# Moving the halving of the row weights to ScalarE, and reordering ScalarE, VectorE and GpSimd around it

## The chip, the cores and the metric

The kernel runs on one core of one Trainium2 chip. The metric is the device time of one execution in microseconds (us), the median of several runs. Fewer is better.

## What is computed

Two residual layers on `x` of shape (128, 128, 2048), batch by channel by time.

```python
def _L0_cond_ref(x, weights, condition):
    W = weights[condition]                       # (128, 128, 128), one of 16 per batch row
    return jnp.einsum('bct,bcd->bdt', x, W)

def _L1_cond_ref(u, length, log_dt, C, log_A_real, A_imag, D):
    mask = (jnp.arange(Lq) < length[:, None]).astype(u.dtype)
    u_m = u * mask[:, None, :]
    kernel = _get_kernel(log_dt, C, log_A_real, A_imag, Lq)   # 64 complex states per channel
    y = jnp.fft.irfft(u_f * k_f, n=n)[..., :Lq]               # causal convolution along time
    y = y + u_m * D[:, None]
    return y * mask[:, None, :]

x = x + _L0_cond_ref(x, L0_cond_weights, itok_B_0_15)
x = x + _L1_cond_ref(x, itok_B_8_3872, ...)
```

The first layer mixes channels of one batch row with a matrix chosen by the row's condition. The second is a state space layer: for each channel a convolution along time, masked by the row's length.

## The kernel before

Time is cut into two halves (segments) of 1024 steps. The work falls into three stages on the core, with one stream of instructions written out for each engine, tied by semaphores.

**Stage 1** (to about 409 us) runs the first layer on the first segment for all 128 batch rows, and on the second segment for 4 rows: load a row (SyncE's queue), one fp32 matmul per 512 columns (line 868), a ScalarE copy out of PSUM (`take_row`, 547), a store of the row (551) to the scratch `x1_dram`. ScalarE also picks the row's matrix into `w_sel` (`pick_w`, 530 and 531): a register is loaded with the row's condition and addresses one of 16 matrices of `w_all`. Set-up of the second layer (tables in `table`, `decay`, the mask) runs beside it.

**Stage 2** (about 409 to 1500 us) runs the second layer on segment 0, channel by channel (`k` from 0 to 127, buffers `j = k % 4`), and beside each channel one of the remaining 124 batch rows of the first layer's segment 1. **Stage 3** (from about 1500 us) runs the second layer on segment 1, for the same channels, without rows.

One channel on TensorE (`channels`, 952 to 978): `drive` (matmuls of the turned inputs `u_hi`, `u_lo` with `b_mat`, into `s_bank`); then for each of four chunks `c` of 256 steps an `advance` (936, state of chunk c to chunk c+1, fp32), `from_chunk` (943, 944: the short convolution within the chunk) and `from_state` (948: the part that comes from the state before the chunk). After chunk 0 it turns the next channel's input (`turn`, 881, waits for the load of that channel, `x1_loaded`). In stage 2 it also makes the matrices of channel k+3 (`make_mats`, 892 to 895) after chunk 2, and multiplies a batch row (`row_in_parts`, 909) after chunks 1 and 3.

A product that needs more than one pass of precision is made in parts: a value is rounded to a high part by a ScalarE copy to type fp32r and the low part is whole minus high (VectorE or GpSimd); `split_mm` (897) makes three matmuls of the parts. So each operand has a pair of steps: `halve_e` / `split_e` for the matrix `e_mat` of channel k+3, `keep_u` / `split_u` for the turned input of channel k+1 (two banks), `keep_s` / `split_s` for the states of chunks 1 to 3 of channel k (and the edge state, c = 4, in stage 2; `halve_edge` for the edge, c = 0, in stage 3), `halve_x` / `split_row` for a batch row, and for its matrix a copy and a subtraction on GpSimd (494, 495) from `w_all_hi`, which ScalarE rounds once for all 16 matrices (628).

Order within a channel, per engine:

- ScalarE (`channels`, 632): `halve_edge` (stage 3), `halve_e(k+3)`, `halve_x` x2 (stage 2), `keep_s` 1, `keep_u` 0, `keep_s` 2, `keep_u` 1, `keep_s` 3, `take_row` 0, `keep_b`, `keep_s` 4, `take_row` 1, `store_row`.
- VectorE (`channels`, 822): `split_s` 0 (stage 3), `mats`, `split_e`, `split_s` 1, `split_u` 0, `split_s` 2, `split_u` 1, `keep_k`, `split_s` 3, `take_y` 0, `halve_k`, `split_b`, `split_k`, `take_y` 1.
- GpSimd (`make_e`, 463; `split_row`, 488): the matrix `e_mat` of a channel, then the low parts of a batch row. It works on the matrix of channel k+4 beside the row of k+1.
- SyncE's queue (`channels`, 388): loads and stores, in one fixed order: next row, `store_b`, the three loads of the Toeplitz matrix of channel k+2 (341, which wait in stage 2 for `k_stored`, the landing of the kernel row's store, line 331), the edge and `b_mat` in stage 3, the load of channel k+3 (326, which waits for `x2_stored`, the landing of the store of channel k-1, the same buffer), the edge store (407), `store_kernel` (331), the store of the channel's result (`store_x2`, 345).

Of the kernel before, what the change touches and what calls it, by code (L numbers as in the profile page):

```python
# [28 lines left out]
B, H, T = 128, 128, 2048  # L29
P = 128  # L30
# [39 lines left out]
def s4d_program(nc, x, cond, length, weights, log_dt, c_in, log_a_real, a_imag, d_in, const_in, out):  # L70
# [10 lines left out]
    with ctx:  # L81
# [42 lines left out]
        ck = [sb(f"ck{i}", [P, 2], fp32r) for i in range(SLOTS)]  # L124
# [36 lines left out]
        w_all_hi = sb("w_all_hi", [P, NCOND, P], fp32r)  # L161
# [17 lines left out]
        w_halved = sem("w_halved")  # L179
# [239 lines left out]
        def _(pool):  # L419
# [43 lines left out]
            def make_e(seg, k, j):  # L463

                if not (isinstance(k, int) and k < SLOTS):
                    pool.wait_ge(gen_made, k - 3 if seg == 0 else H)
                    pool.wait_ge(k_made, k - 3 if seg == 0 else H)
                    pool.wait_ge(e_split, k - 3)
                    pool.wait_ge(e_ready, e_before(seg, k))
                if seg == 0:  # L470
                    pool.tensor_copy(ck[j][:, :], ck_all[:, bass.ds(k, 1), :].rearrange("p a n -> p (a n)"))
# [10 lines left out]
            for k in range(SLOTS):  # L482
                if k:
                    pool.wait_ge(e_ready, e_before(0, k))
                make_e(0, k, k)
            pool.wait_ge(w_halved, 1)

            def split_row(m, j):

                i, n = j % 2, m + ROWS_FIRST  # L490
                which = pool.value_load(cond_sb[0:1, bass.ds(n, 1)], min_val=0, max_val=NCOND - 1)
                pool.wait_ge(row_made, n * NQ - NQ)
                whole, half = (a[:, bass.ds(which, 1), :].rearrange("c k d -> c (k d)") for a in (w_all, w_all_hi))
                pool.tensor_copy(w_hi[i][:, :], half)
                pool.tensor_tensor(w_lo[i][:, :], whole, half.bitcast(fp32), ALU.subtract)
                pool.wait_ge(row_halved, m + 1)
                for at in range(0, SEG, PIECE):
# [4 lines left out]
            split_row(0, 0)  # L502

            def channels(g, with_rows):
                for j in range(SLOTS):
                    make_e(0, g * SLOTS + j, j)
                    if with_rows or j < 3:
                        split_row(g * SLOTS + (j - 3), (j + 1) % SLOTS)
# [10 lines left out]
        def _(act):  # L519
# [13 lines left out]
            def halve_x(m, j, q):  # L533
# [5 lines left out]
                ins = nc.scalar.activation(x_hi[i][:, cols], row_x[j][:, cols], ACT.Copy)  # L539
                if q == NQ - 1:  # L540
                    ins.then_inc(row_halved, 1)
# [42 lines left out]
            def halve_e(seg, k, j):  # L584
                act.wait_ge(e_ready, e_before(seg, k) + 3)
                if not (isinstance(k, int) and k < SLOTS):
                    act.wait_ge(y_made, k * NQ - 3 * NQ)
# [439 lines left out]
```

## Time and profile before

| | |
|---|---|
| median of 3 runs | 2332.75 us (2325.25 to 2340.6) |
| the profiled execution | 2340.6 us, its span 2338.8 us |
| TensorE busy | 2172.4 us (93%) |
| VectorE, ScalarE, GpSimd busy | 1555.4, 1453.9, 1228.4 us (67%, 62%, 53%) |
| chain of work that ended last | DMA 56%, SyncE's queue 17%, TensorE 13% |
| bytes moved | 716.27 MB, mean 306 GB/s |

The profiled execution is the slowest of the three runs shown; durations below are its own. Engines are PE (TensorE matmul), PEld (its weight load), DVE (VectorE), ACT (ScalarE), POOL (GpSimd), and a q behind a name is that engine's sequencer, which waits, computes registers and issues DMAs. TensorE is busy almost throughout stages 2 and 3, but matmuls are pipelined and their ends modelled, so a busy share near one is not proof that TensorE sets the pace. The chain of work that ended last goes through transfers for more than half of the span.

### The profile page before, as it was taken

How to read it: one execution, taken by the hardware profiler on the slowest of the kernel's cores; microseconds unless marked ns; L12 is line 12 of the kernel's file. 1: busy time of each engine (PE TensorE's matmuls, PEld its weight loads, DVE VectorE, ACT ScalarE, POOL GpSimd, SP SyncE). 2: the span in 40 equal slices, each digit the busy share in tenths (PEclk: the TensorE clock that was granted, in tenths of full speed). 3: DMA queues.
4: the chain of work that ended last, by engine and by line, in shares of the span. 5: the costliest groups of instructions: out<-in, count | busy, mean ns of one | idle time of the engine just before them, and what ended most of it. 6: DMA issues, size and time to landing. Idle time of an engine off the chain costs nothing.

```text
span 2338.8 us, 62564 instructions
## 1 busy us (share of the span) xinstructions
PE 2172.4 (93%) x15101; PEld 1898.1 (81%) x15101; DVE 1555.4 (67%) x3359; ACT 1453.9 (62%) x4107; POOL 1228.4 (53%) x1987
## 2 busy tenths in 40 slices
PE   6777877999999999999999999899999999999998
PEld 2222225999889999899998889899999999999998
DVE  4999204777767777677776667666666666666665
ACT  4555556677667667667766766555565555555554
POOL 0994504777677677677777666433333333333330
PEclk9999999999999999999999999999999999999999
DMA  8999999999999999999999999788889888889887
GB/s 315 420 413 363 388 373 329 320 315 321 320 322 328 325 329 322 323 330 328 320 323 319 320 324 324 230 262 257 260 267 263 260 258 258 254 256 267 262 261 222
DMA packets 337445, 716.27 MB, mean 306 GB/s; under 512 B 39554, under 2 KB 170884, under 8 KB 337412
## 3 DMA queue, kind: packets, MB, share of 16 engines
q1 hardware_dynamic: 300548, 581.66, 78.4%
q10 hardware_dynamic: 36864, 134.23, 14.1%
q8 instruction: 13, 0.21, 0.0%
q14 instruction: 20, 0.16, 0.0%
HBM read 395.92 MB, written 319.82 MB: 306 GB/s over the span
## 4 chain that ended last, share of the span: by engine, by line
DMA 56%; SPq 17%; PE 13%; issue 7%; ACTq 4%; ACT 4%; DVE 0%; DVEq 0%
DMA out<-decay 31%; DMA k_scratch<-k_rows 21%; SPq L341 9%; PE bank L868 5%; SPq L326 4%; ACTq L530 3%; DMA row_x<-in_x 2%; SPq L407 2%; ACT row_y L547 2%; PE bank L899 2%; PE bank L900 2%; PE bank L901 2%; ACT w_sel L531 1%; PE bank L936 1%; ACTq L551 1%
## 5 line engine op out<-in xcount | busy, mean ns | idle before, releaser
L793 DVE TENSOR_TENSOR u_lo<-bank,u_hi 128x512 fp32r<-128x512 f32 x512 | 354.2, 692 | 256.4 <-ACT u_hi L606 255.0
L499 POOL TENSOR_TENSOR x_lo<-row_x,x_hi 128x256 fp32r<-128x256 f32 x496 | 361.5, 759 | 230.0 <-ACT x_hi L539 230.0
L547 ACT ACTIVATE row_y<-bank 128x512 f32<-128x512 f32 x512 | 301.6, 589 | 215.3 <-PE bank L901 115.3
L805 DVE COPY_PREDICATED decay<-mask,bank 128x512 f32<-128x512 uint8 x512 | 377.9, 738 | 85.6 <-PE bank L901 85.5
L799 DVE TENSOR_TENSOR s_lo<-state,s_hi 128x128 fp32r<-128x128 f32 x768 | 284.6, 371 | 188.4 <-ACT s_hi L618 188.1
L944 PE MATMUL bank<-toep,u_odd 128*128 128x128 f32 x2048 | 393.4, 274 | 0.0
L868 PE MATMUL bank<-row_x,w_sel 128*128 128x512 f32 x528 | 267.8, 636 | 91.7 <-ACT w_sel L531 61.0
L899 PE MATMUL bank<-t_hi,u_hi 128*128 128x256 f32 x1024 | 352.3, 344 | 0.0
L475 POOL TENSOR_TENSOR outer<-par 128x256 f32<-128x256 f32 x512 | 338.5, 682 | 20.5
L472 POOL COPY par<-table 128x71 f32 (+1 forms) x256 | 61.7, 241 | 533.5 <-DVE e_lo L788 517.7
L944 PEld LDWEIGHTS bank<-toep,u_odd 128*128 128x128 f32 x2048 | 313.7, 189 | 0.0
L868 PEld LDWEIGHTS bank<-row_x,w_sel 128*128 128x128 f32 x528 | 94.5, 197 | 262.2 <-ACT row_y L547 152.1
L899 PE MATMUL bank<-e_hi,s_hi 128*128 128x256 f32 x896 | 306.5, 342 | 0.0
L606 ACT ACTIVATE u_hi<-bank 128x512 fp32r<-128x512 f32 x512 | 302.6, 591 | 0.0
L900 PE MATMUL bank<-t_lo,u_hi 128*128 128x256 f32 x1024 | 288.7, 282 | 0.0
L901 PE MATMUL bank<-t_hi,u_lo 128*128 128x256 f32 x1024 | 288.3, 282 | 0.0
L936 PE MATMUL bank<-state,r_mat 128*128 128x128 f32 x1280 | 268.3, 291 | 11.7 <-ACT state L615 9.1
L881 PE MATMUL bank<-eye_r,tile_r 128*128 128x128 f32 x2048 | 225.6, 253 | 47.5 <-DMA decay<-x_scratch 46.1
L615 ACT ACTIVATE state<-bank 128x128 f32<-128x128 f32 x768 | 211.8, 276 | 84.7 <-PE bank L936 82.4
L618 ACT ACTIVATE s_hi<-state 128x128 fp32r<-128x128 f32 x768 | 239.0, 311 | 24.4
L900 PE MATMUL bank<-e_lo,s_hi 128*128 128x256 f32 x896 | 253.2, 283 | 0.0
L901 PE MATMUL bank<-e_hi,s_lo 128*128 128x256 f32 x896 | 252.8, 282 | 0.0
(140 smaller groups left out, 5020.6 us busy)
## 6 DMA issues: line engine op xcount, KB each, us to landing
row_x<-in_x SPq DMA_DIRECT2D x256, 512.0 KB, 7.2
x_scratch<-row_y ACTq DMA_DIRECT2D x256, 512.0 KB, 6.9
decay<-x_scratch SPq DMA_DIRECT2D x256, 512.0 KB, 5.3
out<-decay SPq DMA_DIRECT2D x256, 512.0 KB, 5.4
b_scratch<-b_mat SPq DMA_DIRECT2D x128, 256.0 KB, 7.5
t_hi<-k_scratch SPq DMA_DIRECT2D x256, 128.0 KB, 4.2
t_lo<-k_scratch SPq DMA_DIRECT2D x256, 128.0 KB, 4.1
b_mat<-b_scratch SPq DMA_DIRECT2D x128, 256.0 KB, 3.6
```

Of the source, the lines that this page charges most:

```text
L475: pool.tensor_tensor(outer[:, n, :].rearrange("p (a b) -> p a b", b=LOW), par[j][:, p0:p0 + LOW].unsqueeze(2).to_broadcast([P, LOW, LOW]), ...
L499: last = pool.tensor_tensor(x_lo[i][:, cols], row_x[j][:, cols], x_hi[i][:, cols].bitcast(fp32), ALU.subtract)
L547: nc.scalar.activation(row_y[j][:, q * BANK:(q + 1) * BANK], from_bank[:, :], ACT.Copy).then_inc(row_taken, 1)
L606: nc.scalar.activation(u_hi[j % 2][:, 4 * q:4 * q + 4, :], blocks, ACT.Copy).then_inc(u_half, 1)
L793: v.tensor_tensor(u_lo[j % 2][:, blocks, :], t_bank[q][:, :].rearrange("s (k b) -> s k b", b=B), u_hi[j % 2][:, blocks, :].bitcast(fp32), ...
L805: v.copy_predicated(tile[j][:, cols], mask[:, seg * SEG + q * BANK:seg * SEG + (q + 1) * BANK], y_bank[q][:, :]).then_inc(y_taken, 1)
L868: mm(to_bank[:, :], w_sel[j][:, :], row_x[j][:, q * BANK:(q + 1) * BANK], start=True, stop=True).then_inc(row_made, 1)
L899: mm(to, w_hi, m_hi, start=start, stop=False, skip_group_check=True)
L900: mm(to, w_hi, m_lo, start=False, stop=False, skip_group_check=True)
L901: return mm(to, w_lo, m_hi, start=False, stop=stop, skip_group_check=True)
L936: mm(s_bank[j % 2][:, c * P:(c + 1) * P], r_mat[j][:, :], whole[:, :], start=False, stop=True, skip_group_check=True).then_inc(s_made, 1)
L944: mm(y[:, P:CHUNK], u_odd[i][:, c, :], toep[j][:, P - 1::-1], start=False, stop=True, skip_group_check=True)
```

## The change

The rounded copy of all 16 matrices, `w_all_hi`, goes. In its place ScalarE makes, for each batch row of stage 2, two 128 x 128 copies (`halve_w`): the matrix into `w_sel` and its rounded form into `w_hi`, behind a register load of the row's condition (`condition_of`). GpSimd's `split_row` loses its register load, its wait for TensorE and the copy to `w_hi`, and keeps the subtractions. It now runs for row k'-2 behind the matrix of channel k', where it ran for row k'-3; `make_e` no longer waits for `gen_made`, `k_made` and `e_split` but for `y_made` (all products of channel k'-4), and `ck` has two buffers. `halve_e` loses its own wait for `y_made`.

The order within a channel becomes:

- ScalarE: `halve_x` x2 and `condition_of` (stage 2), `halve_edge` (stage 3), `keep_s` 1, `halve_w` (stage 2), `keep_s` 2, `halve_e(k+3)`, `keep_u` 0, `keep_u` 1, `keep_s` 3, the rest as before.
- VectorE: `split_s` 0 (stage 3), `split_s` 1, `mats`, `split_s` 2, `split_e`, `split_u` 0, `split_u` 1, `split_s` 3, `keep_k`, `take_y` 0, the rest as before.

```diff
@@ make_e (GpSimd)
-                    pool.wait_ge(gen_made, k - 3 if seg == 0 else H)
-                    pool.wait_ge(k_made, k - 3 if seg == 0 else H)
-                    pool.wait_ge(e_split, k - 3)
+                    pool.wait_ge(y_made, k * NQ - 3 * NQ)
                     pool.wait_ge(e_ready, e_before(seg, k))
                 if seg == 0:
-                    pool.tensor_copy(ck[j][:, :], ck_all[:, bass.ds(k, 1), :].rearrange("p a n -> p (a n)"))
+                    pool.tensor_copy(ck[j % 2][:, :], ck_all[:, bass.ds(k, 1), :].rearrange("p a n -> p (a n)"))
@@ first matrices (GpSimd)
+                if k == 2:
+                    pool.wait_ge(gen_made, 1)
+                if k == 3:
+                    pool.wait_ge(gen_made, 2)
                 make_e(0, k, k)
-            pool.wait_ge(w_halved, 1)
@@ split_row (GpSimd)
-                i, n = j % 2, m + ROWS_FIRST
-                which = pool.value_load(cond_sb[0:1, bass.ds(n, 1)], min_val=0, max_val=NCOND - 1)
-                pool.wait_ge(row_made, n * NQ - NQ)
-                whole, half = (a[:, bass.ds(which, 1), :].rearrange("c k d -> c (k d)") for a in (w_all, w_all_hi))
-                pool.tensor_copy(w_hi[i][:, :], half)
-                pool.tensor_tensor(w_lo[i][:, :], whole, half.bitcast(fp32), ALU.subtract)
+                i = j % 2
                 pool.wait_ge(row_halved, m + 1)
+                pool.tensor_tensor(w_lo[i][:, :], w_sel[j][:, :], w_hi[i][:, :].bitcast(fp32), ALU.subtract)
...
-            split_row(0, 0)
+            for m in range(2):
+                split_row(m, m)
...
-                    if with_rows or j < 3:
-                        split_row(g * SLOTS + (j - 3), (j + 1) % SLOTS)
+                    if with_rows or j < 2:
+                        split_row(g * SLOTS + (j - 2), (j + 2) % SLOTS)
@@ ScalarE
+            def condition_of(m):
+                return act.value_load(cond_sb[0:1, bass.ds(m + ROWS_FIRST, 1)], min_val=0, max_val=NCOND - 1)
+            def halve_w(m, j, which):
+                w = w_all[:, bass.ds(which, 1), :].rearrange("c k d -> c (k d)")
+                nc.scalar.activation(w_sel[j][:, :], w, ACT.Copy)
+                nc.scalar.activation(w_hi[j % 2][:, :], w, ACT.Copy).then_inc(row_halved, 1)
...
             def halve_e(seg, k, j):
                 act.wait_ge(e_ready, e_before(seg, k) + 3)
-                if not (isinstance(k, int) and k < SLOTS):
-                    act.wait_ge(y_made, k * NQ - 3 * NQ)
...
-            nc.scalar.activation(w_all_hi[:, :, :], w_all[:, :, :], ACT.Copy).then_inc(w_halved, 1)
             for q in range(NQ):
                 halve_x(0, 0, q)
+            halve_w(0, 0, condition_of(0))
@@ channels (ScalarE)
-                    if seg == 1:
-                        halve_edge(k, j, g)
-                    if third:
-                        halve_e(third[0], k + 3, j3)
                     if next_row:
                         for q in range(NQ):
                             halve_x(k + 1, j1, q)
+                        which = condition_of(k + 1)
+                    if seg == 1:
+                        halve_edge(k, j, g)
                     keep_s(seg, k, j, 1)
-                    if after:
-                        keep_u(k + 1, j1, 0)
+                    if next_row:
+                        halve_w(k + 1, j1, which)
                     keep_s(seg, k, j, 2)
-                    if after:
-                        keep_u(k + 1, j1, 1)
+                    if third:
+                        halve_e(third[0], k + 3, j3)
+                    for q in range(NQ):
+                        if after:
+                            keep_u(k + 1, j1, q)
                     keep_s(seg, k, j, 3)
@@ channels (VectorE)
+                    split_s(seg, k, j, 1)
                     if third:
                         mats(third[0], k + 3, j3)
+                    split_s(seg, k, j, 2)
+                    if third:
                         split_e(k + 3, j3)
-                    split_s(seg, k, j, 1)
-                    if after:
-                        split_u(k + 1, j1, 0)
-                    split_s(seg, k, j, 2)
-                    if after:
-                        split_u(k + 1, j1, 1)
+                    for q in range(NQ):
+                        if after:
+                            split_u(k + 1, j1, q)
+                    split_s(seg, k, j, 3)
                     if makes:
                         keep_k(k + 3, j3)
-                    split_s(seg, k, j, 3)
                     take_y(seg, k, j, 0)
@@ make_mats (TensorE)
-                split_mm(k_part, ck[j][:, 0:1]..., ck[j][:, 1:2]..., ...)
+                split_mm(k_part, ck[i][:, 0:1]..., ck[i][:, 1:2]..., ...)
```

## Rows read from the trace of the kernel before

**Rows 1.** Engines in stages 2 and 3: span, busy us, granted clock, DMA share

```profile
core 0: us, PE busy (x) PEld busy (x) DVE busy (x) ACT busy (x) POOL busy (x), PEclk, DMA share, GB/s
409.00:1500.00 1091.00, 1067.01 (x7748) 981.10 (x7746) 763.58 (x1742) 751.19 (x2113) 764.21 (x1350) 1.00 0.95 320
1500.00:2338.00 838.00, 802.06 (x6590) 789.16 (x6590) 552.28 (x1262) 480.36 (x1517) 261.57 (x480) 1.00 0.87 257
```

**Rows 2.** What SyncE's queue waited for, 500 to 1400 us, then 1600 to 2200 us

```profile
SPq L341 <- DMA k_scratch<-k_rows: 231.9, 103, 3.4
...
SPq L326 <- DMA out<-decay: 111.5, 91, 2.3
```

**Rows 3.** Line 345 (store of a channel), 480 to 1400 us, then 1560 to 2290 us

```profile
L345 SPq DMA_DIRECT2D out<-decay x106: 332/332/338, 480.9 to 1398.7; - x106
...
L345 SPq DMA_DIRECT2D out<-decay x111: 360/364/365, 1564.1 to 2284.3; - x111
```

**Rows 4.** Timeline of TensorE, one channel of stage 2

```profile
911.14 0.40 PE L899 MATMUL bank<-u_hi,b_mat 128*128 128x512 f32 x1
...
913.95 0.49 PE L936 MATMUL bank<-state,r_mat 128*128 128x128 f32 x2
...
917.51 0.38 PE L936 MATMUL bank<-state,r_mat 128*128 128x128 f32 x2
...
919.72 0.40 PE L899 MATMUL bank<-u_hi,b_mat 128*128 128x512 f32 x1
```

**Rows 5.** Timeline of ScalarE in the same channel

```profile
912.27 0.42 ACT L588 ACTIVATE e_hi<-e_mat 128x256 fp32r<-128x256 f32 x1 [0.69 <-ACT row_y L547]
912.60 1.14 ACT L539 ACTIVATE x_hi<-row_x 128x512 fp32r<-128x512 f32 x2
913.64 0.26 ACT L615 ACTIVATE state<-bank 128x128 f32<-128x128 f32 x1
```

**Rows 6.** Line 530, the register load and its arithmetic on ScalarE's sequencer

```profile
L530 ACTq FUSED_REGOPS  x246: 37/152/170, 14.8 to 367.5; - x123
L530 ACTq TENSOR_LOAD <-cond_sb x134: 275/419/1602, 14.3 to 367.1; - x134
```

**Rows 7.** Timeline of GpSimd in stage 2: first and last step of one channel's matrix

```profile
908.09 0.18 POOL L471 CAST ck<-ck_all 128x2 fp32r x1
...
910.11 0.86 POOL L480 TENSOR_TENSOR e_mat<-outer 128x256 f32<-128x256 f32 x1
```

**Rows 8.** Timeline of TensorE, one channel of stage 3

```profile
1894.27 0.33 PE L899 MATMUL bank<-u_hi,b_mat 128*128 128x384 f32 x1
...
1895.31 0.38 PE L936 MATMUL bank<-edge,r_mat 128*128 128x128 f32 x2
...
1896.74 0.45 PE L936 MATMUL bank<-state,r_mat 128*128 128x128 f32 x2
...
1900.06 0.28 PE L899 MATMUL bank<-e_hi,s_hi 128*128 128x256 f32 x1
...
1900.42 0.34 PE L899 MATMUL bank<-u_hi,b_mat 128*128 128x384 f32 x1
```

**Rows 9.** Timeline of ScalarE in the channel of rows 8

```profile
1895.73 0.28 ACT L615 ACTIVATE state<-bank 128x128 f32<-128x128 f32 x1 [0.58 <-PE bank L936]
...
1897.67 0.31 ACT L618 ACTIVATE s_hi<-state 128x128 fp32r<-128x128 f32 x1
1897.89 0.37 ACT L605 ACTIVATE u_odd<-bank 128x256 f32<-128x256 f32 x1
1898.16 0.59 ACT L606 ACTIVATE u_hi<-bank 128x512 fp32r<-128x512 f32 x1
1898.63 0.28 ACT L615 ACTIVATE state<-bank 128x128 f32<-128x128 f32 x1
1898.94 0.31 ACT L618 ACTIVATE s_hi<-state 128x128 fp32r<-128x128 f32 x1
```

**Rows 10.** Timeline of VectorE in the channel of rows 8

```profile
1898.78 0.69 DVE L793 TENSOR_TENSOR u_lo<-bank,u_hi 128x512 fp32r<-128x512 f32 x1
1899.39 0.28 DVE L799 TENSOR_TENSOR s_lo<-state,s_hi 128x128 fp32r<-128x128 f32 x1
```

More of the change, by code:

```diff
@@ L123, in s4d_program @@
         ck_all = sb("ck_all", [P, H, 2], fp32r)
-        ck = [sb(f"ck{i}", [P, 2], fp32r) for i in range(SLOTS)]
+        ck = [sb(f"ck{i}", [P, 2], fp32r) for i in range(2)]
         b_mat = [sb(f"b_mat{i}", [P, 2, 2, P], fp32r) for i in range(SLOTS)]
@@ L160, in s4d_program @@
         x_lo = [sb(f"x_lo{i}", [P, SEG], fp32r) for i in range(2)]
-        w_all_hi = sb("w_all_hi", [P, NCOND, P], fp32r)
         w_hi = [sb(f"w_hi{i}", [P, P], fp32r) for i in range(2)]
@@ L178, in s4d_program @@
         x1_stored = [sem(f"x1_stored{i}") for i in range(SLOTS)]
-        w_halved = sem("w_halved")
         row_halved = sem("row_halved")
@@ L538, in halve_x @@
                     act.wait_ge(x_loaded[j], n * 4 + (16 - j * 4))
-                ins = nc.scalar.activation(x_hi[i][:, cols], row_x[j][:, cols], ACT.Copy)
-                if q == NQ - 1:
-                    ins.then_inc(row_halved, 1)
+                nc.scalar.activation(x_hi[i][:, cols], row_x[j][:, cols], ACT.Copy)
+            def condition_of(m):
[4 more added lines that the diff above has]
+                nc.scalar.activation(w_hi[j % 2][:, :], w, ACT.Copy).then_inc(row_halved, 1)
             def take_row(n, j, q, from_bank):
@@ L891, in make_mats @@
                     pe.wait_ge(b_ready, k)
-                split_mm(k_part, ck[j][:, 0:1].to_broadcast([P, P]), ck[j][:, 1:2].to_broadcast([P, P]), e_hi[j][:, :], e_lo[j][:, :], start=True, stop=True)
+                split_mm(k_part, ck[i][:, 0:1].to_broadcast([P, P]), ck[i][:, 1:2].to_broadcast([P, P]), e_hi[j][:, :], e_lo[j][:, :], start=True, stop=True)
                 for p in range(2):
```

## Prediction

> **What bounds the kernel now.** I read the windows by stage first, then the waits of SyncE's queue, then the issue times of one store per channel, and last the timelines of TensorE, ScalarE, VectorE and GpSimd over a single channel of each stage. The windows show TensorE busy for 1067 of 1091 us in stage 2 and for 802 of 838 us in stage 3, at a granted clock of 1.00, with the DMA engines at 0.95 and 0.87 [rows 1]. That alone would say "TensorE". The waits say something else. SyncE's queue waits in nearly every channel for one thing: in stage 2 for the landing of the kernel row's store (103 waits, 231.9 us in 900), in stage 3 for the landing of the store of an earlier channel (91 waits, 111.5 us in 600), and for no compute engine in either stretch [rows 2]. So the queue runs free, at the pace of its own round of transfers, and the engines follow it. Its pace is read from the store of line 345, one per channel: (1398.7 - 480.9) / 105 = 8.74 us a channel in stage 2, (2284.3 - 1564.1) / 110 = 6.55 us in stage 3 [rows 3].
>
> TensorE's own pace is read from a channel in which it waited for nothing. In stage 2 its channel is 919.72 - 911.14 = 8.58 us [rows 4]: 0.16 us below the queue. In stage 3 it is 1900.42 - 1894.27 = 6.15 us [rows 8]: 0.40 us below the queue. These two gaps are what the change can use up unseen. A delay on TensorE below them costs nothing, as it only eats time that TensorE spends waiting for the next channel's load; above them TensorE becomes the bound and the excess counts once per channel. In turn a gain on TensorE's side gives nothing while the queue sets the pace.
>
> **The change, stage 2.** Times here count from the start of `drive`, 911.14. What ScalarE owes TensorE first is the state of chunk 1, without which `advance` 1 can't start. Before, it runs the copy of e (912.27), two copies of x (912.60) and starts the state at 913.64, that is at 2.50; `advance` 1 starts at 2.81 [rows 4, 5]. The change takes the e copy, 912.60 - 912.27 = 0.33 us, from in front of it and puts a register load there. By line 530 of stage 1 the load takes 0.42 us (median) and the arithmetic behind it 0.15 us (median) [rows 6]: 0.57 us. It is work of the sequencer, which runs ahead of the engine while the two x copies take 913.64 - 912.60 = 1.04 us [rows 5], so I cost it at nothing: the state starts at about 2.50 - 0.33 = 2.17. If the cover failed entirely it would start at 2.17 + 0.57 = 2.74, which is 0.24 later than now; if the load starts only with the second x copy, at 1.65, it ends at 1.65 + 0.57 = 2.22, which is still before 2.50. Then come the two w copies, each the pitch of a 128 x 128 copy, which is 1897.89 - 1897.67 = 0.22 us [rows 9], so 0.44 us. They fall into the time in which ScalarE would have to wait for `advance` 1 anyway: it ends at 2.81 + 0.49 = 3.30 [rows 4].
>
> From there ScalarE's order is new: state 2, e, u of both banks, state 3. I add its pitches, all from neighbouring starts: 0.31 from a state to its rounding (1898.63 to 1898.94), 0.22 to the next copy, 0.33 for e, then per bank 0.27 + 0.47 (1897.89 to 1898.16 to 1898.63) [rows 5, 9]. State 2 starts 0.04 us behind the end of its matmul (as 1895.73 stands to 1895.31 + 0.38 [rows 8, 9]), at 3.34, and state 3 at 3.34 + 0.31 + 0.22 + 0.33 + 2 x 0.74 = 5.68, done 0.28 later at 5.96. `advance` 3 wants it at 917.51 - 911.14 = 6.37 [rows 4]. It fits, with 0.4 us left. The last channels of segment 0 have no row matmuls between these advances, so there it doesn't fit: I put 2 us for the four of them.
>
> GpSimd's matrix for channel k+3 now starts only when channel k-1 is done and takes (910.11 + 0.86) - 908.09 = 2.88 us [rows 7]; with some 0.5 us for the wait and the registers it is ready at about 3.4, and ScalarE wants it at 3.34 + 0.53 = 3.87. That is a new wait with 0.5 us of cover. Behind the e copy are queued both u copies and state 3, so if it fails TensorE waits at `advance` 3, after another 0.4 us. The row's low parts come later by the w copies, but serve the next channel. What GpSimd loses (a copy, a load) was in its idle time. The later `keep_k` delays the kernel row by about 0.5 us; the queue picks it up a whole channel later, when it has its turn in the fixed order. So stage 2 keeps the queue's 8.74 us: I take 0, with bounds of -0.1 us (no stall of ScalarE's at all, and a queue that follows) and +0.3 us a channel. Over 120 channels that is -12 and +36 us.
>
> One rule of the Trainium skill bears on the load: "DMA: Bandwidth & Descriptors", in the section on latency and other measured facts, gives a register load a floor of about 600 ns. Line 530 shows a median of 419 ns and a least of 275 ns [rows 6], so the trace doesn't agree with a floor; by the page the uncovered load would be 0.18 us worse.
>
> **The change, stage 3.** No rows here, so what is left of the change is the order. Count from the start of `advance` 1, 1896.74. Now, ScalarE gives state 2 between the two u banks, and state 3 last; the last `from_state` starts 1900.06 - 1896.74 = 3.32 behind `advance` 1 without any wait [rows 8]. In the new order u of bank 0 may start only behind state 2, and state 2 can't start before `advance` 1 is done. That serial chain is the cost:
>
> - state 2 at 0.45 + 0.04 = 0.49
> - its rounding + 0.31, e + 0.22, u of bank 0 + 0.33: 1.35
> - u of bank 1 + 0.74: 2.09; its rounding + 0.27: 2.36
> - state 3 + 0.47: 2.83; its rounding + 0.31: 3.14 [rows 5, 9]
> - VectorE's `split_u` 1 starts 1898.78 - 1898.16 = 0.62 behind the rounding of u: 2.98 [rows 9, 10]
> - `split_s` 3 behind it, + (1899.39 - 1898.78) = 0.61: 3.59, and 0.28 long: 3.87 [rows 10]
>
> With 0.04 for the hand-over the last `from_state` starts at 3.91 in place of 3.32, so TensorE stalls 0.59 us in each channel, right before the channel's end. Its pace becomes 6.15 + 0.59 = 6.74. The queue's is 6.55. Now TensorE sets the pace, and the excess is 0.19 us. I add 0.04 for loads that are still late now and then, because the queue's transfers scatter: 0.23 x 124 channels (128 less the first four, where the edges' first loads set the time) = 29 us. Bounds: nothing, if the u copies or the subtraction turn out hidden (the queue's 0.40 us covers two thirds of the stall already), and 0.59 x 124 = 73 us if late loads and the stall simply add up. I take the value near the lower end, since a slower TensorE lets the queue get ahead.
>
> ScalarE wants e at 1896.74 - 1894.27 + 1.02 = 3.49 after the channel's start [rows 8], and GpSimd gives it at about 3.4, if it takes as long as in stage 2 [rows 7]: just in time, and each 0.1 us more would be 0.1 us more of stall. Removing the 16-matrix rounding and adding row 0's w copies at the start of stage 2 about cancel; I put 1 us.
>
> **Sum.** 0 + 2 + 29 + 1 = +32 us. Against the profiled execution, 2340.6 us, that is 2372.6 us. The runs' median is 7.85 us below that execution, so for the median I forecast 2332.75 + 32 = 2365 us, 1.4% slower.
>
> **Rivals.**
>
> - *The queue still sets the pace* (no change). For it: a gap of 0.40 us in stage 3, and the chain through transfers. Against it: the serial chain of nine pitches, each of them a row. It decides if the stall is under 0.40 us, so if VectorE's last subtraction comes 0.2 us earlier than worked out. Time: 2333 to 2341 us. Chance 0.24.
> - *The register load is not covered* in stage 2. `advance` 1 then starts 0.24 us later than now in most channels, 0.24 - 0.16 = 0.08 above the gap, and more if loads run beyond the median (the longest is 1.6 us [rows 6]); with 0.3 us a channel it is + 36 us on top: 2401 us. Against it: the x copies last 1.04 us. Chance 0.10.
> - *Stall and late loads add up* in stage 3: 0 + 2 + 73 + 1: 2409 us. For it: the queue's round is nearly as long as TensorE's. Chance 0.08.
> - *Stage 2 gets faster*, because ScalarE's state 1 comes 0.3 us earlier, and stage 3's chain is hidden: -12 + 3, 2324 us, inside 1%. To be over 1% faster the queue's round itself would have to shrink by 0.2 us in stage 2; nothing touches it. Chance of that 0.03.
> - *The clock drops* in stage 3. TensorE would now idle 0.6 us in every channel. At 1.2 GHz in place of 2.4 GHz the 6.15 us would be 12.3 us, + 5.7 x 124 = some 700 us. The rows speak against it: stage 3 idles 36 us of 838 now at a clock of 1.00 [rows 1]. Chance 0.01. The Trainium skill speaks for it: "TensorE: Matmul & The Clock Gate", on a second failure mode, says that frequent short idling of TensorE between groups of matmuls can make the clock go back and forth.
>
> The forecast itself has the remaining 0.54, with its own range of 2348 to 2385 us.
>
> **Range and chances.** About 1% (23 us) is what a measurement of this kernel can tell from no change. Slower by more than that: the forecast's part above 2356 us, 0.45 of its 0.54, and the rivals of the load, the adding up and the clock, 0.19: 0.64. Within 1%: the queue's rival with the faster stage 2, 0.24, and the low part of the forecast, 0.09: 0.33. Faster: 0.03. The range runs from 2333, the queue's rival, to 2402, the load's, and leaves out the adding up, the clock and the faster cases.
>
> **What would show it.** In the profile after: store issues of line 345 still 8.74 us apart in stage 2, and some 6.78 us apart in stage 3; SyncE's queue waiting for VectorE's `take_y` in stage 3, where it waits for no engine now; TensorE's idle time in front of the last `from_state` (lines 899 to 901) some 0.6 us a channel, released by `s_lo` of VectorE; almost no waits for the load of line 326 left; and state 1 of ScalarE at 2.2 to 2.3 in stage 2. The prediction is wrong if line 345's spacing in stage 3 stays at 6.55 us, or if in stage 2 it goes over 8.85 us, most likely then with e or state 3 as the releaser.

## The result, and the profile after

The changed kernel takes 2437.35 us (median of 4 runs, 2433.55 to 2446.72), the kernel before 2333.15 us on the same chip: 1.045 times, with a 95% interval of 1.041 to 1.050. The forecast was 2365 us, range 2333 to 2402. So the direction was right and the size was not: +104 us in place of +32. The profiled executions have spans of 2436.3 and 2338.8 us, 97.5 us apart.

The two stages as windows of the changed kernel; columns as in [rows 1], with which they compare:

```profile
core 0: us, PE busy (x) PEld busy (x) DVE busy (x) ACT busy (x) POOL busy (x), PEclk, DMA share, GB/s
409.00:1540.00 1131.00, 1062.66 (x7638) 970.22 (x7637) 823.34 (x1721) 789.50 (x2319) 706.05 (x1212) 1.00 0.97 305
1545.00:2436.00 891.00, 829.48 (x6644) 797.08 (x6642) 645.42 (x1273) 482.93 (x1528) 277.61 (x499) 1.00 0.75 243
```

The clock is 1.00 in both, the full of TensorE's two levels (2.4 GHz), though TensorE now idles 61.5 us of 891 in stage 3 where it idled 36 of 838 [rows 1]. The rival of the clock is out; the second failure mode that the Trainium skill describes in "TensorE: Matmul & The Clock Gate" did not show in any profile of this study (the mean granted clock is 0.99 in each). The line to stop at is VectorE's: 823 us of 1131 in stage 2, where it had 764 of 1091. It got no work in stage 2, and yet is busy 0.728 of the time in place of 0.700 while the channels come more slowly.

The store of each channel, line 343 now, 480 to 1400 us and 1640 to 2240 us (duration ns min/median/max, first and last start in us):

```profile
L343 SPq DMA_DIRECT2D out<-decay x100: 332/332/338, 486.8 to 1398.2; - x100
...
L343 SPq DMA_DIRECT2D out<-decay x86: 360/364/365, 1642.6 to 2234.0; - x86
```

That is (1398.2 - 486.8) / 99 = 9.21 us a channel in stage 2 and (2234.0 - 1642.6) / 85 = 6.96 us in stage 3, where [rows 3] gave 8.74 and 6.55. So 0.47 x 120 = 56 us come from stage 2, where I had put nothing, and 0.41 x 124 = 51 us from stage 3, where I had put 29. By the starts of `drive` on TensorE the parts are 57.7 us in stage 2 and 46.6 us in stage 3, less 6.8 us at the start and between the stages: the 97.5 us of the spans.

Waits of the changed kernel, TensorE's and SyncE's, 500 to 1400 us and then 1700 to 2300 us (us in total, times, longest):

```profile
PEld bank L903 <- DVE e_lo L792: 65.2, 98, 0.8
...
PEld bank L940 <- ACT state L617: 11.7, 24, 0.7
...
SPq L405 <- ACT edge L617: 128.8, 98, 2.0
SPq L343 <- DVE decay L809: 67.9, 98, 0.7
...
SPq L339 <- DMA k_scratch<-k_rows: 5.3, 13, 0.8
...
PEld bank L903 <- DVE s_lo L803: 55.0, 86, 0.6
...
SPq L343 <- DVE decay L809: 176.5, 86, 2.2
```

Each stage has one new wait on TensorE, in every channel (the wait for `state` comes in one channel of four, and is taken up below). In stage 2 it stands before `make_mats` for `e_lo` (`split_e`), in stage 3 before the last `from_state` for `s_lo` (`split_s` 3). SyncE's queue, which waited for landings [rows 2], now waits mostly for ScalarE and VectorE: it follows.

**Stage 3**, one channel of it: TensorE, then VectorE, then ScalarE (start us, duration us, in brackets the idle time and its releaser).

```profile
1998.83 0.46 PE L940 MATMUL bank<-state,r_mat 128*128 128x128 f32 x2
...
2002.74 0.39 PE L903 MATMUL bank<-e_hi,s_hi 128*128 128x256 f32 x1 [0.43 <-DVE s_lo L803]
...
2003.20 0.34 PE L903 MATMUL bank<-u_hi,b_mat 128*128 128x384 f32 x1
...
2001.04 1.45 DVE L797 TENSOR_TENSOR u_lo<-bank,u_hi 128x512 fp32r<-128x512 f32 x2 [0.34 <-ACT u_hi L608]
2002.41 0.28 DVE L803 TENSOR_TENSOR s_lo<-state,s_hi 128x128 fp32r<-128x128 f32 x1
...
1999.32 0.28 ACT L617 ACTIVATE state<-bank 128x128 f32<-128x128 f32 x1 [0.89 <-PE bank L940]
...
2000.15 0.37 ACT L607 ACTIVATE u_odd<-bank 128x256 f32<-128x256 f32 x1
```

The last `from_state` starts 2002.74 - 1998.83 = 3.91 us behind `advance` 1: the figure forecast, to the hundredth. What follows was not in the forecast: from there to the next `drive` it is 2003.20 - 2002.74 = 0.46 us, where [rows 8] have 0.36.

**Stage 2**, one channel of it, the `drive` at 937.37: TensorE, VectorE, GpSimd, then ScalarE.

```profile
937.37 0.40 PE L903 MATMUL bank<-u_hi,b_mat 128*128 128x512 f32 x1
...
942.11 0.38 PE L948 MATMUL bank<-toep,u_odd 128*128 128x128 f32 x2
942.94 0.39 PE L903 MATMUL bank<-e_hi,ck 128*128 128x256 f32 x1 [0.45 <-DVE e_lo L792]
...
946.41 0.39 PE L903 MATMUL bank<-u_hi,b_mat 128*128 128x512 f32 x1
...
940.70 0.57 DVE L761 TENSOR_TENSOR m_mat<-halves,par 128x128 f32<-128x128 f32 x1
941.19 0.82 DVE L803 TENSOR_TENSOR s_lo<-state,s_hi 128x128 fp32r<-128x128 f32 x1
941.94 0.95 DVE L792 TENSOR_TENSOR e_lo<-e_mat,e_hi 128x256 fp32r<-128x256 f32 x1
...
940.66 0.46 POOL L491 TENSOR_TENSOR w_lo<-w_sel,w_hi 128x128 fp32r<-128x128 f32 x1 [0.43 <-ACT w_hi L545]
941.08 3.09 POOL L494 TENSOR_TENSOR x_lo<-row_x,x_hi 128x256 fp32r<-128x256 f32 x4
...
939.58 0.27 ACT L617 ACTIVATE state<-bank 128x128 f32<-128x128 f32 x1
...
941.00 0.40 ACT L590 ACTIVATE e_hi<-e_mat 128x256 fp32r<-128x256 f32 x1
```

ScalarE does what was forecast: state 1 starts at 2.21 (forecast 2.17), and `e_hi` is done at 4.03. But a 128 x 128 `s_lo` on VectorE, 0.28 us in [rows 10], takes 0.82 us, and the `e_lo` behind it 0.95 us. Both lie beside GpSimd's `x_lo`. `m_mat` just ahead of them lies beside `w_lo` and takes 0.57 us, where its median in the kernel before is 0.28 us. From the matmul pair at 942.11, after which the pitch is 0.14, to `make_mats` at 942.94 it is 0.83 us, so TensorE stalls 0.69 us. The rest of the channel, 946.41 - 942.94 = 3.47 us, has no slack that could take it back.

One channel in four is worse. Where the loop over groups of four channels turns, the channel takes 9.62 us in the mean where it took 8.94 before, 0.69 us more; the other three take 9.07 in place of 8.66, 0.41 us more (from `drive` to `drive`, 500 to 1400 us). In the other three state 1 comes at 2.21 in place of 2.50 and gives some 0.2 us back at `advance` 1. Where the loop turns it comes at 2.81 where it came at 2.83, because the register load takes 0.88 us there (median) and ends at 2.47. So there the load is not covered and nothing is given back; these are TensorE's 24 waits for `state`.

### The profile page after: what moved, and what is told of

Its sections match the earlier page's. It is cut to its first block, busy times and chain, and to the rows that moved or that the text cites. A ratio compares the mean times of both kernels' runs of the same rounds, so it can differ in the third digit from the quotient of the medians.

```text
span 2436.3 us, 61996 instructions
## 1 busy us (share of the span) xinstructions
PE 2204.3 (90%) x15101; PEld 1902.0 (78%) x15101; DVE 1715.6 (70%) x3359; ACT 1502.1 (62%) x4354; POOL 1185.5 (49%) x1862
## 4 chain that ended last, share of the span: by engine, by line
PE 40%; ACT 20%; issue 13%; DVE 11%; ACTq 8%; DMA 6%; DVEq 1%; SPq 0%; POOL 0%; POOLq 0%
PE bank L903 10%; PE bank L905 7%; PE bank L904 7%; ACT u_hi L608 5%; DMA row_x<-in_x 5%; DVE e_lo L792 5%; PE bank L940 4%; ACT row_y L551 4%; PE bank L885 4%; ACT u_odd L607 3%; PE bank L872 3%; ACTq L539 3%; ACT state L617 3%; DVE s_lo L803 3%; DVE m_mat L761 3%
## 5 line engine op out<-in xcount | busy, mean ns | idle before, releaser
L803 DVE TENSOR_TENSOR s_lo<-state,s_hi 128x128 fp32r<-128x128 f32 x768 | 346.7, 451 | 414.7 <-ACT s_hi L620 414.5
L797 DVE TENSOR_TENSOR u_lo<-bank,u_hi 128x512 fp32r<-128x512 f32 x512 | 340.9, 684 | 60.6 <-ACT u_hi L608 51.1
L494 POOL TENSOR_TENSOR x_lo<-row_x,x_hi 128x256 fp32r<-128x256 f32 x496 | 382.5, 799 | 0.0
L903 PE MATMUL bank<-e_hi,s_hi 128*128 128x256 f32 x896 | 319.6, 357 | 54.4 <-DVE s_lo L803 54.1
L471 POOL TENSOR_TENSOR outer<-par 128x256 f32<-128x256 f32 x512 | 315.1, 636 | 20.6 <-POOL par L468 0.2
L903 PEld LDWEIGHTS bank<-e_hi,s_hi 128*128 128x128 f32 x896 | 170.7, 190 | 86.0 <-DVE s_lo L803 80.6
```

The lines of the kernel that those rows point to most:

```text
L494: last = pool.tensor_tensor(x_lo[i][:, cols], row_x[j][:, cols], x_hi[i][:, cols].bitcast(fp32), ALU.subtract)
L797: v.tensor_tensor(u_lo[j % 2][:, blocks, :], t_bank[q][:, :].rearrange("s (k b) -> s k b", b=B), u_hi[j % 2][:, blocks, :].bitcast(fp32), ...
L803: v.tensor_tensor(s_lo[c][:, :], whole[:, :], s_hi[c][:, :].bitcast(fp32), ALU.subtract).then_inc(s_split, 1)
L903: mm(to, w_hi, m_hi, start=start, stop=False, skip_group_check=True)
```

## The experiments

The experiments ran on three other chips, each beside the kernel before on the same chip: 2319.91 us beside order_alone, u0_early_s3, pool_behind_e and w_by_pool, 2304.85 us beside the two piece sizes, both_mended and mended_queue, 2306.33 us beside w_alone and before_again. So ratios are what compares. Theory A at first: stage 3 is the serial chain of the forecast, and stage 2 is VectorE stretched beside GpSimd, because the new order puts subtractions of two SBUF inputs there. Rival B: the w copies and the register load on ScalarE.

### order_alone: the two orders without the moves

The kernel before with the new orders of ScalarE's and VectorE's `channels` from the diff above, and nothing else of it.

> The kernel before with only the two new orders (ScalarE and VectorE, both stages); the rounding of w stays with w_all_hi and GpSimd, and GpSimd's waits stay as before. Theory A (the orders cost it all: in stage 2 e's subtraction comes behind state 2 and runs beside GpSimd's row subtractions, which stretch it; in stage 3 both u banks stand behind state 2): stage 2 near 9.1 us a channel, stage 3 near 6.9, in all about 2430 us. Theory B (stage 2 is slow through what moved to ScalarE and through GpSimd's new wait for y_made): stage 2 stays at 8.74, stage 3 goes to 6.9, in all about 2380 us.

2462.79 us, 1.063 times (1.057 to 1.068): more than the whole change costs, and more than the 2430 us of theory A. The stores are 9.41 us apart in stage 2 and 6.94 in stage 3, and no w copy is on ScalarE. TensorE waits in every channel of stage 2 for `e_lo`, but `e_lo` itself is not stretched (500 to 1400 us; ns min/median/max):

```profile
PEld bank L898 <- DVE e_lo L787: 90.3, 96, 1.0
...
L756 DVE TENSOR_TENSOR r_mat<-halves,par x96: 774/818/826, 499.5 to 1393.8; 128x128 f32<-128x128 f32 x96
...
L787 DVE TENSOR_TENSOR e_lo<-e_mat,e_hi x96: 410/411/414, 501.7 to 1396.0; 128x256 fp32r<-128x256 f32 x96
```

GpSimd keeps the schedule of the kernel before here, so `x_lo` starts at 2.38 us of the channel, where the changed kernel has 3.80. It meets `r_mat`, `m_mat` and `s_lo` 2, which take 0.82 us each, and is over when `e_lo` runs. `e_lo` is done at 5.81 in place of 5.60 (medians), and the channel is 9.41 in place of 9.21 us. So the orders alone are enough for a loss of this size, by the mechanism of theory A but on other instructions; which ones are hit depends on where GpSimd works.

### u0_early_s3: stage 3's chain undone

```diff
+                    if seg == 1 and after:
+                        keep_u(k + 1, j1, 0)
                     keep_s(seg, k, j, 2)
...
-                    for q in range(NQ):
+                    for q in range(seg, NQ):
```

The same is done for `split_u` on VectorE.

> The changed kernel, with u of bank 0 put back in front of state 2 on ScalarE and VectorE, in stage 3 only. Theory A: state 3's low part is ready 0.74 us earlier, the stall of 0.59 us and TensorE's restart behind it go, and the queue's round sets the pace again: 6.55 us a channel in place of 6.96, about 46 us less, 2391 us. Rival (GpSimd's matrix, now held back until channel k-1 is done, makes e and all behind it late): the pace stays above 6.8 us, 2430 us or more.

2381.78 us, 1.026 times (1.021 to 1.032). Stage 3 goes from 6.96 to (2239.0 - 1642.2) / 92 = 6.49 us a channel, stage 2 stays at 9.21, and SyncE's queue waits for landings again in stage 3:

```profile
SPq L324 <- DMA out<-decay: 97.6, 84, 2.2
```

So stage 3's loss is the u copies behind state 2, as forecast: 0.47 x 124 = 58 us less than in the changed kernel, and 2437.35 - 2381.78 = 56 us of measured time. These two come from different chips, but the paces that the loss sets are the same on both: 9.21 us in stage 2 here and in the changed kernel, and 6.96 in stage 3 there and in pool_behind_e, which ran on the chip of this run.

### pool_behind_e: GpSimd's subtractions kept away from `split_e`

```diff
                     make_e(0, g * SLOTS + j, j)
+                    pool.wait_ge(e_split, g * SLOTS + (j + 1))
                     if with_rows or j < 2:
```

GpSimd does the same work, later: it starts the row only when `split_e` of this channel is done.

> The changed kernel, with one wait more: in stage 2 GpSimd's row subtractions start only when VectorE has done the subtraction of e for the channel. Theory A (contention of GpSimd and VectorE): split_s 2 and split_e take 0.29 and 0.42 us in place of 0.82 and 0.95, make_mats no longer waits, and stage 2 goes from 9.20 to about 8.74 us, the queue's pace: about 2382 us. Theory B (e is late by its place in ScalarE's order): make_mats waits as long as before, 2437 us.

2377.47 us, 1.026 times (1.021 to 1.031). One added wait takes stage 2 from 9.21 to (1395.9 - 485.2) / 105 = 8.67 us. All of `e_lo` in stage 2 (500 to 1400 us; ns min/median/max), first of the changed kernel, then of this one:

```profile
L792 DVE TENSOR_TENSOR e_lo<-e_mat,e_hi x98: 943/947/952, 499.8 to 1392.5; 128x256 fp32r<-128x256 f32 x98
```

```profile
L793 DVE TENSOR_TENSOR e_lo<-e_mat,e_hi x104: 424/425/427, 500.7 to 1393.7; 128x256 fp32r<-128x256 f32 x104
```

The same instruction takes 0.52 us less, in every channel. A rule of the Trainium skill says why: "SBUF — State Buffer", in the section on two separate sides, calls the port pair that VectorE and GpSimd share an exclusive lock, which a VectorE instruction with two SBUF inputs or a GpSimd one holds to its end while the other is blocked (GpSimd's here reads SBUF, which the page asks for). The trace agrees: `s_lo` and `e_lo` have two inputs in SBUF; `u_lo`, which reads one from PSUM, runs beside the same GpSimd work at a median of 676 ns, and is not stretched.

### piece128 and piece512: another size of GpSimd's instruction

`x_lo` of a row is made in pieces of `PIECE` = 256 columns. The same 1024 columns are made here in 8 pieces of 128 and in 2 of 512.

```diff
-PIECE = 256
+PIECE = 128
```

> The changed kernel with GpSimd's row subtractions cut into 8 pieces of 128 columns in place of 4 of 256; the same work in smaller instructions. If a VectorE subtraction that meets one of GpSimd's waits for that instruction to end, the 0.53 us that split_s 2 and split_e lose each become some 0.25, make_mats waits about 0.5 us less, and stage 2 goes from 9.20 to about 8.75 us a channel: about 2385 us. If the two engines merely share a rate, nothing changes: 2437 us. If neither engine meets the other and the order alone makes e late: 2437 us.

> The changed kernel with GpSimd's row subtractions in 2 pieces of 512 columns (about 1.5 us each). If VectorE's subtraction waits for GpSimd's running instruction, split_s 2 or split_e loses over 1 us, and stage 2 goes to 9.6 to 10.4 us a channel: 2490 to 2580 us. If the rate is shared: 9.2 us, 2437 us.

2382.37 us, 1.034 times (1.032 to 1.037), with 128 columns; 2567.31 us, 1.113 times (1.111 to 1.115), with 512. The stores of stage 2 are 8.72 and 10.29 us apart, as expected if VectorE waits (8.75, and 9.6 to 10.4). `e_lo` in both:

```profile
L792 DVE TENSOR_TENSOR e_lo<-e_mat,e_hi x103: 672/677/682, 503.5 to 1392.7; 128x256 fp32r<-128x256 f32 x103
```

```profile
L792 DVE TENSOR_TENSOR e_lo<-e_mat,e_hi x88: 1478/1481/1484, 505.4 to 1399.8; 128x256 fp32r<-128x256 f32 x88
```

Over the undisturbed 0.425 us that is 0.25, 0.52 and 1.06 us for 128, 256 and 512 columns: it doubles with GpSimd's piece, while the columns in sum, VectorE's work and both orders are the same. Bandwidth shared between the two would not depend on the cut; waiting for the instruction that runs does. Here is one channel of piece512, VectorE and then GpSimd:

```profile
904.91 1.37 DVE L803 TENSOR_TENSOR s_lo<-state,s_hi 128x128 fp32r<-128x128 f32 x1
906.21 1.48 DVE L792 TENSOR_TENSOR e_lo<-e_mat,e_hi 128x256 fp32r<-128x256 f32 x1
907.62 1.28 DVE L797 TENSOR_TENSOR u_lo<-bank,u_hi 128x512 fp32r<-128x512 f32 x2
...
904.80 2.61 POOL L494 TENSOR_TENSOR x_lo<-row_x,x_hi 128x512 fp32r<-128x512 f32 x2
```

Two pieces, 1.3 us each, hold up two VectorE instructions, one each. The third, `u_lo`, comes when both pieces are through.

### w_by_pool: the w copies and the register load back on GpSimd

The changed kernel with `w_all_hi` and the old body of `split_row` (its wait for TensorE one row earlier than in the kernel before), without `condition_of` and `halve_w` on ScalarE.

> The changed kernel, with the rounding of w back where it was: w_all_hi once at the start, a register load and a copy on GpSimd for each row, no w copies and no register load on ScalarE. Theory A: e's copy hardly moves, as state 2 waits for its matmul, and GpSimd's row work still lies beside VectorE's e: within 12 us of 2437. Theory B: stage 2 goes back towards 8.74 us, about 2385 us.

2377.2 us, 1.025 times (1.019 to 1.030): a miss for theory A as I had put it. Stage 2 is as fast as in pool_behind_e, stage 3 stays slow. Rival B would read this as its proof. The trace doesn't: `e_hi` of ScalarE starts at 3.63 us of the channel with the w copies and without them (medians). What moved is GpSimd, which now does a register load and a copy first, so that `w_lo` starts at 3.77 in place of 3.29 and `x_lo` at 4.31 in place of 3.80. The wait of TensorE's weight loads for `e_lo` (500 to 1400 us) falls from 65.2 us, 98 times, to

```profile
PEld bank L909 <- DVE e_lo L798: 22.1, 56, 1.2
```

`s_lo` 2 now mostly escapes, at a median of 0.44 us in place of 0.82, and `m_mat` takes 0.29 in place of 0.56; `e_lo` still takes 0.95, but is done 0.44 us sooner. So the move costs here mainly not by what it puts on ScalarE (pool_behind_e keeps all of that, and is as fast) but by what it takes off GpSimd: 0.5 us of other work that had kept the two engines apart.

### w_alone: the moves without the orders

The kernel before with `condition_of` and `halve_w` on ScalarE and the short `split_row` on GpSimd; both orders, `ck`, and the waits of `make_e` and `halve_e` as before.

```diff
@@ channels (ScalarE), the order of before
                     if next_row:
                         for q in range(NQ):
                             halve_x(k + 1, j1, q)
+                        which = condition_of(k + 1)
                     keep_s(seg, k, j, 1)
+                    if next_row:
+                        halve_w(k + 1, j1, which)
                     if after:
                         keep_u(k + 1, j1, 0)
```

> The kernel before with one part of the change alone: the copies of w, and with them the register load that picks w, go from GpSimd to ScalarE; both orders and the early start of GpSimd's matrices stay as before. In the changed kernel ScalarE's first state came 0.3 us earlier although the load and the copies stood there, so I hold that this part costs nothing. Here the copy of e stays in front, so the load stands at about 1.6 us of the channel and the copies between the first state and u. Theory A (nearly all of the loss comes from the two orders): TensorE's channel in stage 2 stays under the queue's 8.7 us, at most u_odd comes 0.44 us later; 1.00 to 1.015 times before. Rival B (load and copies on ScalarE cost by themselves, and stage 2's loss of 0.5 us a channel is half theirs): 1.02 or more.

2341.86 us, 1.015 times (1.012 to 1.018): at the edge between the two, so neither theory as put. Stage 2 is (1396.8 - 484.0) / 101 = 9.04 us a channel, against 8.68 for the kernel before on that chip. All of the register load, and TensorE's waits for a state, 500 to 1400 us:

```profile
L537 ACTq TENSOR_LOAD <-cond_sb x100: 275/855/1501, 502.4 to 1394.8; - x100
...
PEld bank L941 <- ACT state L617: 78.8, 200, 1.3
```

Two waits in each channel. With the copy of e still in front, the load starts at 1.45 us of the channel and takes 0.86 us in the median, which runs past the x copies; state 1 starts at 2.65 where it started at 2.50, and the w copies push state 2 further. `advance` 1 is 0.17 us later than before, `advance` 3 is 0.35 us later, and the channel is 0.36 us longer. So the rival "register load is not covered" is a real mechanism in the old order. In the new one the e copy is gone from the front, and with a load of 0.54 us (median) it is covered in three channels of four, but not where the loop turns. The parts don't add: the orders alone cost 143 us and the moves alone 36 us, but the whole only 104.

### both_mended: both causes undone together

The edits of u0_early_s3 and pool_behind_e, on the changed kernel.

> The changed kernel with both repairs: u of bank 0 in front of state 2 in stage 3, and GpSimd's row subtractions behind VectorE's e in stage 2. The two stages are apart in time, so the gains should add: 2437 - 56 - 60 = about 2321 us, the time of the kernel before, as the queue's round then sets both stages (8.7 and 6.5 us). If something else of the change still costs, it stays over 2345 us.

2306.82 us (10 runs), 1.001 times (0.999 to 1.003). The loss is gone within what the runs can tell, and nothing is won. The early state 1, which should have given 0.2 us a channel in stage 2, doesn't come here. The register load and TensorE's wait for a state, 500 to 1400 us:

```profile
L540 ACTq TENSOR_LOAD <-cond_sb x104: 279/730/1833, 500.2 to 1397.8; - x104
...
PEld bank L945 <- ACT state L618: 22.6, 42, 1.1
```

With a median of 0.73 us the load runs past the x copies: state 1 starts at 2.44 (median) in place of 2.21, and `advance` 1 at 2.86, later than the 2.81 of the kernel before. In pool_behind_e the load takes 0.75 us and state 1 starts at 2.40. So the load of the moved work is covered only in part once the stall for `e_lo` is gone, and it eats what the new order gains.

### mended_queue: both_mended with another order of SyncE's queue

If the round of transfers were what is left, `store_kernel` sooner before the Toeplitz loads that wait for it should help.

```diff
-                    if then:
+                    if then and seg == 1:
                         load_toeplitz(then[0], k + 2, j2, then[2])
...
-                    if third:
-                        load_x1(third[0], k + 3, j3, third[2])
...
                     store_x2(seg, k, j)
+                    if third:
+                        load_x1(third[0], k + 3, j3, third[2])
+                    if then and seg == 0:
+                        load_toeplitz(then[0], k + 2, j2, then[2])
```

> The last one, with SyncE's queue reordered so that no transfer's landing is waited for in the round in which it was issued: stage 2 loads the Toeplitz matrix of channel k+2 and the input of k+3 behind the stores of the round, stage 3 stores channel k ahead of the load of k+3. If the queue's round sets the pace of both stages, they fall to TensorE's own: stage 2 to 8.4 to 8.5 us a channel, stage 3 to 6.2 to 6.3: 2321 - 25 - 35 = about 2260 us. If the DMA engines' rate sets it, or TensorE does already, it stays near 2320 us.

2339.72 us, 1.016 times (1.013 to 1.018), which is 1.4% more than both_mended on the same chip, where I expected 2.6% less. TensorE and the queue, 500 to 1400 us:

```profile
PEld bank L910 <- DMA toep<-k_scratch: 36.3, 41, 1.9
...
SPq L403 <- ACT edge L620: 126.7, 102, 2.4
SPq L329 <- DVE k_rows L789: 42.3, 102, 0.5
```

The queue's wait for the kernel row's landing is gone, but the edge store, now ahead of the loads, holds them for ScalarE, and the Toeplitz matrix reaches TensorE late in four channels of ten. Stage 3 is slower too (6.53 us a channel in place of 6.38, by the starts of `drive`); its queue now waits for VectorE's `decay`, with the load of the next input behind it. So this order trades one wait for another. It shows that taking the landing's wait away is not enough for a gain, but is no clean test of what that wait costs; for that the waits of TensorE in before_again and the result of w_alone stand.

### before_again: the kernel before on another chip

> The kernel before, unchanged, profiled on the chip of the last runs, since the first trace of it comes from another chip and its runs here are 1% shorter (2304.85 against 2333.15 us). Theory A (what sets its pace is the round of transfers, and that is what differs between chips): TensorE's own spans are the same, and the whole 28 us lie in the spacing of the stores in stages 2 and 3, 8.6 to 8.7 and about 6.4 us. Rival: the difference lies in the setup ahead of 400 us.

It ran on the chip of w_alone, which is not that of both_mended but has nearly the same time before. The span is 2305.0 us against 2338.8. By the starts of `drive`, 6.0 us of the 33.8 lie ahead of stage 2, 6.2 in it (8.66 against 8.72 us a channel), 0.5 between the stages, and 21.3 in stage 3 (6.40 against 6.57). TensorE's waits in 500 to 1400 us, here:

```profile
PEld bank L936 <- ACT state L615: 23.9, 94, 0.5
...
PEld bank L881 <- issue: 3.5, 10, 0.7
PE bank L881 <- DMA decay<-x_scratch: 1.5, 6, 0.5
```

and its window of stage 2:

```profile
409.00:1500.00 1091.00, 1073.82 (x7812) 989.69 (x7811) 775.47 (x1755) 752.73 (x2126) 768.97 (x1350) 1.00 0.95 321
```

So stage 3's pace differs by chip, as a pace that transfers set would, while stage 2's hardly does: there TensorE is busy 98% of the time, in 94 of 104 channels its weight load waits for state 1, and the waits for a transfer come to under 4 us of 900. I had expected all of the difference in the two spacings; four fifths of it are there.

## Why the prediction was wrong, point by point

- **What bounds stage 2: wrong.** The forecast read 8.58 us as TensorE's own pace "in which it waited for nothing", with 0.16 us free below the queue's 8.74. That channel contains a wait for state 1: in the changed kernel, where state 1 is early, `advance` 1 starts at 939.96 - 937.37 = 2.59, and in [rows 4] at 2.81. The waits of the kernel before have it in 66 of 103 channels (500 to 1400 us):

```profile
PEld bank L936 <- ACT state L615: 16.8, 66, 0.5
```

And the queue's wait for a landing [rows 2] was taken as a sign that it sets the pace. w_alone shows that it doesn't: 0.35 us more on TensorE's path became 0.36 us more in the channel, none of it absorbed. On the chip of the first trace late loads add to it now and then: the median channel is 8.58 us and the mean 8.73.
- **"So stage 2 keeps the queue's 8.74 us: I take 0": the step that failed**, by 56 us. The bound of +0.3 us a channel was too low as well; 0.47 came. The sum of stage 2 follows ScalarE's copies and GpSimd's matrix. It has no term for VectorE at all, and so none for `split_e`, which `make_mats` waits for, and it puts the row's low parts at nothing because they "serve the next channel". VectorE's subtractions at their new places meet GpSimd's: two stretches of 0.53 us make 1.06 us, some 0.7 of it reaches TensorE at `make_mats`, and the early state 1 gives 0.2 back in three channels of four. Shown by pool_behind_e and by the two piece sizes. The trace of the kernel before had the sign. All `s_lo` of its stage 2, where those of states 1 and 2 lie beside `x_lo`:

```profile
L799 DVE TENSOR_TENSOR s_lo<-state,s_hi x309: 271/416/865, 504.7 to 1398.7; 128x128 fp32r<-128x128 f32 x155
```

The same subtraction takes 0.28 us in stage 3 [rows 10].
- **The ScalarE side of stage 2: right in three channels of four.** State 1 at 2.21 (2.17 forecast), state 3 at 942.79 - 937.37 = 5.42 (5.68 forecast, in time as said), the w copies covered. The load, costed at nothing, is not covered where the loop turns: state 1 comes at 2.81 there, 0.02 sooner than before. GpSimd's matrix came at 2.86, sooner than the 3.4 forecast, and is no wait.
- **Stage 3's chain: right, the term too small.** 3.91 us as worked out, and u0_early_s3 shows that it is the u copies. The forecast pace was 6.74 + 0.04 = 6.78, the 0.04 for late loads, and 6.96 came. No load is late any more. From 6.74 it is 0.02 us for a later `advance` 1, 0.10 us for the restart of the last `from_state` (0.46 in place of 0.36), and in every fourth channel 0.27 us more (7.13 against 6.87), where the loop turns, and in the one behind it 0.10 us more: 0.09 in the mean. With TensorE as the bound these count; under the queue's pace they had not shown. 51 us in place of 29.
- **Start and tail, +3 us: wrong sign, small.** -6.8 us.
- **The rivals.** "Stall and late loads add up" gave 2409 us by another mechanism than the one that came: its 0.59 us a channel over 6.55 would be 7.14. "The queue still sets the pace" is out in both stages, "stage 2 gets faster" too. The register load is covered in three channels of four of this kernel, and uncovered in w_alone and in part in both_mended. No rival had VectorE and GpSimd in each other's way.
- **What would show it:** the signs named for stage 3 came, but for the spacing (6.96 us in place of 6.78): the queue waits for VectorE's `decay` in 86 of 86 channels, and no wait for the load of line 324 (326 before) is left there. For stage 2 the forecast named its own failure, a spacing over 8.85 us with e as the releaser, but without the mechanism.

Open: why the register load takes a median of 0.54 us in the changed kernel, 0.73 us in both_mended and 0.86 us in w_alone, and why it is longer where the loop turns. It wasn't tried.

## What to carry to other kernels

Before an instruction of VectorE with two inputs in SBUF is moved, look at GpSimd's timeline at its new place: beside GpSimd's subtractions it took half to four fifths of one of them longer here, so either keep them apart (a wait on GpSimd, which had 2.6 us of idle time here, cost nothing that the runs show) or cut GpSimd's work into smaller pieces. An engine's own pace must be read from a channel in which nothing is late, and a queue that waits for its own transfers sets the pace only if the engines wait for it; look at the bound engine's waits for what it gets. A step that frees an engine can cost: w_by_pool was faster with more work on GpSimd. And where a loop turns, look at the channel for itself; a median over all channels hides it.

## What the runs showed of the hardware that I had not expected

- A VectorE subtraction with two SBUF inputs, beside GpSimd's subtractions, waits for the one that runs: +0.25, +0.52 and +1.06 us on a 0.425 us instruction for GpSimd pieces of 128, 256 and 512 columns (which take 0.48, 0.78 and 1.32 us, medians), with minimum and maximum within 10 ns of each other. One with an input in PSUM is not touched (676 to 692 ns throughout).
- In stage 3 of the changed kernel the same happens beside `outer`, off the path. The edge's `s_lo` is 570 ns there and 275 ns before (medians, 1700 to 2300 us).
- ScalarE's register load ran from 275 to 1501 ns in one kernel and to 1833 ns in another, with medians of 506 to 855 ns between kernels, so its cover has to be reckoned with the long ones.
- The kernel before takes 1.2% less on one chip than on another (2306.33 and 2333.15 us), mostly in stage 3. Where VectorE's lateness sets the pace, the chips agree: 9.21 us in stage 2 of the changed kernel and of u0_early_s3, 6.96 us in stage 3 of the changed kernel and of pool_behind_e. So the whole change should have a larger ratio on the faster chip; it was timed on one chip alone, so that isn't shown.
